# Record gathers of a graph kernel moved ahead of five waits of GpSimd

**Profile.** How to read it: one execution, slowest core, us unless ns; L and a number is a source line. 1 busy time by engine, 2 the same in 40 slices (tenths; PEclk the granted TensorE clock), 3 DMA queues, 4 the chain that set the end, 5 groups by cost and what they waited for, 6 DMA issues and landing times. The chain is left out here.

```text
span 3148.2 us, 17626 instructions
## 1 busy us (share of the span) xinstructions
PE 460.7 (15%) x3241; PEld 419.2 (13%) x3241; DVE 2329.0 (74%) x4677; ACT 185.8 (6%) x313; POOL 2261.4 (72%) x2225
## 2 busy tenths in 40 slices
PE   1100000000001002300000130200000003554555
PEld 1000000000001002300000130200000003454444
DVE  9887988898797558865878866795737415777778
ACT  0000000000000011001010000200100000111111
POOL 7777777777767677477475777777777777777770
PEclk9999999999999996655555565655555556676767
DMA  1223232222492242367343224003111034555553
GB/s 34 24 24 51 30 30 24 31 25 24 54 32 26 46 126 47 79 101 145 104 130 116 52 35 97 26 22 83 55 40 54 25 74 112 139 140 138 147 128 89
DMA packets 370989, 216.88 MB, mean 69 GB/s; under 512 B 257938, under 2 KB 329016, under 8 KB 370872
## 3 DMA queue, kind: packets, MB, share of 16 engines
q0 software_dynamic: 73968, 74.33, 14.0%
q1 hardware_dynamic: 206334, 76.90, 12.8%
q10 hardware_dynamic: 90570, 64.49, 8.8%
HBM read 130.49 MB, written 92.41 MB: 71 GB/s over the span
## 5 line engine op out<-in xcount | busy, mean ns | idle before, releaser
L979 POOL DMA_INDIRECT arena<-in_x_dram,arena x784 | 800.6, 1021 | 262.6 <-issue 256.3
L1174 POOL DMA_INDIRECT arena<-x_d,arena x392 | 412.7, 1053 | 126.6 <-issue 126.6
L1003 POOL DMA_INDIRECT arena<-rec_d,e_idx x341 | 347.9, 1020 | 103.9 <-issue 103.3
L1044 POOL DMA_INDIRECT x_d<-arena x325 | 321.9, 990 | 101.8 <-issue 101.5
L1017 POOL DMA_INDIRECT arena<-hist_d,arena x199 | 202.6, 1018 | 115.9 <-issue 59.1
L1509 PE MATMUL ps_all<-arena 128*128 128x128 f32 x1176 | 229.8, 382 | 166.4 <-DVEq L2785 166.4
L1509 PEld LDWEIGHTS ps_all<-arena 128*128 128x128 f32 x1176 | 220.5, 292 | 177.8 <-issue 167.9
L1384 PE MATMUL ps_all<-ident,arena 128*128 128x128 f32 x236 | 63.7, 432 | 828.1 <-DVEq L1591 828.1
L1943 DVE TENSOR_TENSOR ps_all<-arena,ps_all 128x640 f32<-128x640 f32 (+4 forms) x160 | 73.8, 513 | 115.7 <-DMA arena<-hist_d,arena 113.3
L1384 PEld LDWEIGHTS ps_all<-ident,arena 128*128 128x128 f32 x236 | 43.3, 218 | 847.6 <-DVEq L1591 847.6
L1011 POOL DMA_INDIRECT arena<-rec_d,arena x100 | 102.2, 1022 | 58.5 <-issue 30.2
(11 more groups left out here) (434 smaller groups left out, 2120.3 us busy)
## 6 DMA issues: line engine op xcount, KB each, us to landing
x_d<-arena ACTq DMA_DIRECT2D x48, 520.0 KB, 3.0
arena<-x_d SPq DMA_DIRECT2D x48, 520.0 KB
arena<-in_x_dram,arena POOLq DMA_INDIRECT x784
rec_d<-arena ACTq DMA_DIRECT2D x14, 896.0 KB, 10.8
arena<-in_x_dram ACTq DMA_DIRECT2D x48, 256.0 KB
out_dram<-arena ACTq DMA_DIRECT2D x48, 256.0 KB, 2.5
hist_d<-arena SPq DMA_DIRECT2D x9, 1120.0 KB, 9.7
arena<-m_d SPq DMA_DIRECT2D x196, 51.0 KB
```

What stands on the lines that cost most here:

```text
L979: nc.gpsimd.indirect_dma_start(hidden[h][:, c, a * C:(a + 1) * C], None, x, bass.IndirectOffsetOnAxis(ap=gx[:, a, g * GC + c:g * GC + c + ...
L1003: nc.gpsimd.indirect_dma_start(rec[:, REC_AT[k] + c, :], None, rec_d, bass.IndirectOffsetOnAxis(ap=e_idx[:, at:at + 1], axis=0), bounds_ch ...
L1044: nc.gpsimd.indirect_dma_start(x1_d[0:N], bass.IndirectOffsetOnAxis(ap=rec[:, c, 66:67].bitcast(I32), axis=0), rec[:, c, 0:XW], None, boun ...
L1174: nc.gpsimd.indirect_dma_start(got[h][:, c, :], None, x1_d[0:N], bass.IndirectOffsetOnAxis(ap=src_g[:, at:at + 1], axis=0), bounds_check=N ...
```

**Timings so far.**

- median of three runs (lowest to highest): 3143.45 us (3142.99 to 3146.95)
- profiled execution, its span: 3150.28 us, 3148.2 us
- GpSimd busy: 2261.4 us (72%), 2225 instructions
- VectorE busy: 2329.0 us (74%)
- record gathers of `records` (L1003): 341, 347.9 us busy, 103.9 us idle before them
- level records (L1011): 100, 102.2 us busy, 58.5 us idle before them
- history gathers (L1017): 199, 202.6 us busy, 115.9 us idle before them
- VectorE waiting for histories at L1943: 113.3 us, 3 times, longest 61.2 us

**Computes.**

```python
def l0(f, w, src, dst):                 # x, edge_weight
    for _ in range(10):
        up = maximum(f[dst] - f[src], 0.0) * sqrt(w)[:, None]
        f = f + maximum(segment_max(up, src, num_segments=N), 0.0)
    return f
def l1(feat, edge_attr, weight, bias, src, dst):
    msg = (feat * maximum(out_deg, 1.0)[:, None] ** -0.5)[src] + edge_attr
    agg = segment_sum(msg, dst, num_segments=N)
    return (agg @ weight) * maximum(in_deg, 1.0)[:, None] ** -0.5 + bias
x = layernorm(x + l0(x, edge_weight, src, dst))
x = layernorm(x + l1(x, edge_attr, weight, bias, src, dst))
```

**Change tried.** Five numbers and one list change: how many columns GpSimd fills in at each place, and of which class. In all 188 record gathers instead of 122 are issued between the BR records and the rest histories; 14 instead of 80 are left between those and the wait for `s_restd`. After the fifth block's histories the columns are AU instead of BU. The total stays 341.

```diff
             records(BR, 0, COLS_OF[BR])
             bu = [(BU, c) for c in range(COLS_OF[BU])]
-            fill_in(bu, 20)
+            fill_in(bu, 42)
             pool.wait_ge(s_full, 1)
             for g in range(len(LEVELS)):
                 level_records(g)
             pool.wait_ge(s_hist, HIST * 16)
             level_histories(0)
             level_histories(1)
-            fill_in(bu, 14)
+            fill_in(bu, 36)
             level_histories(2)
-            fill_in(bu, 12)
+            fill_in(bu, 16)
             for b in range(3):
                 pool.wait_ge(*block_stored(b))
             level_histories(3)
-            fill_in(early_au, 36)
+            fill_in(early_au, 47)
             pool.wait_ge(*block_stored(3))
             level_histories(4)
-            fill_in(bu, 20)
+            fill_in(bu, 27)
             pool.wait_ge(*block_stored(4))
             level_histories(5)
-            fill_in(bu, 20)
+            fill_in(early_au, 20)
             pool.wait_ge(*block_stored(5))
             pool.wait_ge(s_cfill, FILLED.index(6) + 1)
             for c in range(NRE):
                 ends_from_history(rest_in[:, c, :], rest_at[:, c:c + 1], s_cgot[0],
                                   CAPS[BR][0] + LEVEL_AT[REST])
             fill_in(early_au, len(early_au))
             fill_in(bu, len(bu))
             pool.wait_ge(s_restd, 1)
             fill_in(late_au, len(late_au))
```

**Effect.** The kernel needs nearly the same time, 0.15% more.

| | before | with the change |
|---|---|---|
| median of 17 runs each (lowest to highest) | 3146.08 us (3142.99 to 3147.96) | 3149.39 us (3146.89 to 3154.48) |
| ratio to before, 95% interval | | 1.0015 (1.0008 to 1.0022) |
| profiled execution, its span | 3150.28 us, 3148.2 us | 3154.48 us, 3152.5 us |

The kernel became slower, by a little that is clear of noise. Both profiled executions lie above the median of their kernel: before took 3150.28 us where its median is 3146.08, and the change 3154.48 us where its median is 3149.39. Their spans differ by 4.3 us. By the diff, the columns that are AU instead of BU come after the histories of the sixth block, which is the last.

The account below looks back on a forecast made before the run. VectorE's level rounds were taken to bound the kernel until the rest rounds end, then GpSimd's gapless issuing. VectorE's lag of near +3.9 us, against GpSimd some 3 us late, left about +1 us: 3144.5 us, range 3140.5 to 3150.

Parts of the forecast that it names:

- the 86 us moved into idle time: GpSimd before the rest histories: 66 record gathers fill waits of 83.7 us, returning as a new wait of about 80 us.
- 0.7 us from the third block: Third level block: 22 gathers take 28.7 us against a wait of 28.3, and about 0.7 us passes to VectorE.
- the end moves by about +1 us: End of the kernel: the last 56 gathers start within 1 us of before, so the time moves about +1 us.
- The lags of +0.7, +1.4, +2.5 and +3.9 us: GpSimd's histories, third to last block: fills overshoot their waits at about 1.30 us a gather; the last lag passes on whole.
- A history is used 3.0 us after the end of its last issue: Level blocks: VectorE uses a history 3.0 us after its last issue (1555.38 to 1558.37), having waited for it.
- GpSimd was only some 3 us late at the last 56 gathers: Before the change: these gathers began near 1886 us, VectorE passed the rest rounds at 1882.6, some 3 us earlier.
- The rest rounds as long as before: VectorE's rest rounds: with VectorE near +3.9 us they end near 1886.5 us, with no added length counted.
- contention: Every block: queued record gathers and larger transfers delay histories and x loads, 10 us on VectorE, 3151 us; slower chance 0.12.

**Why the prediction was right in its limit and wrong in its sizes.**

**The main cause.** The change makes GpSimd late at one wait that VectorE passes on. With 27 instead of 20 record gathers ahead of the last level block's histories, on top of what the earlier fills overshot, the histories started 6.2 us late (1732.87 against 1726.72 us) and VectorE waited 4.24 us for them. The last 56 record gathers may start only when VectorE's rest rounds are over. They started 5.0 us late, and all that follows on GpSimd with them. With this one fill put back to 20 in the change the kernel took 3146.0 us, against 3146.21 us before and 3149.39 us with the change. With this one fill made 31 in the kernel before, and nothing else changed, it took 3150.85 us (ratio 1.0016, where the change has 1.0015). With 34 instead of 27 in the change VectorE's wait grew by a further 8.6 us, and the kernel took 3158.54 us.

**Right: the 86 us moved into idle time bring nothing.** The prediction said that the wait for the end of the rest rounds takes back what is won, as a new wait of about 80 us. It was 86.6 us. With every fill cut so that GpSimd is in time everywhere, 52 gathers still moved, the kernel took 3145.26 us, ratio 0.9996 (0.9987 to 1.0005).

**Right in the place, by luck in a part.** The prediction had the third and the last block pass their lags on to VectorE, and the last one's is what the chip paid for. It counted 0.7 us from the third block towards the end. VectorE was 1.7 us late there, 0.6 us of it from the histories, and all of it was gone by the next load of x, for which VectorE waited 1.9 us less (5.10 against 7.01), and VectorE began the fifth block even with before (1696.71 against 1696.69 us). It was nevertheless 0.8 us late just before the last block's wait, and 0.6 us of that came from the fifth block's histories, for which it waited 0.58 us and had not waited before. So the size of that term was right and its source was not.

**Wrong: the end moves by about +1 us.** The median moved by 3.3 us, the ratio of the runs stands for 4.7 us, and the last 56 gathers of the profiled execution for 5.0 us. The forecast was for hardly any effect, and the effect is clear of noise. The step that failed is the last one. It had VectorE late by 3.9 us and GpSimd with some 3 us to spare, so that the last 56 gathers would start within 1 us of where they did. Instead VectorE's rest rounds ended 7.5 us late, GpSimd had 2.5 us to spare, and the last 56 gathers started 5.0 us late. (Of the 4.9 us between the forecast of 3144.5 us and the 3149.39 us measured, 2.6 us are the starting point, a median of three runs, 3143.45 us, where 17 runs gave 3146.08 us.) Four terms of the sum were off:

- *The lags of +0.7, +1.4, +2.5 and +3.9 us.* They were +2.3, +3.7, +5.1 and +6.2 us. Every gather had been priced at 1.30 us. The 36 ahead of the third block's histories took 48.4 us (1496.56 to 1544.93), 1.34 us each, some of them 1.1 to 1.3 us long without the 0.3 us between them, while VectorE ran level rounds. The trace of before has the same price at its own fill of 36 (1614.05 to 1662.05 us, 1.34 us each), so it could have been read there. The level records also started 0.9 us late, not 0.4 us, as VectorE finished the order later after a longer wait for x (5.78 against 4.31 us).
- *A history is used 3.0 us after the end of its last issue.* At the third block before it was; with the change it was 2.3 us there (1557.78 to 1560.10). At the last block it was 1.8 us with the change (1744.28 to 1746.05) and 1.2 us with 31 and with 34 gathers. So the histories there had some slack before, and of 6.2 us of lag 4.24 us became a wait. This error stood against the first.
- *GpSimd was only some 3 us late at the last 56 gathers.* It was 4.2 us behind VectorE's last instruction (1886.75 against 1882.55), but with the change 1.7 us pass between that instruction and the first gather (1890.09 to 1891.77), a term that the prediction put at nothing. The slack was 2.5 us.
- *The rest rounds as long as before.* They took 2.6 us more, since TensorE's first round took 5.06 instead of 4.27 us, at a mean granted clock of 0.50 instead of 0.62 in it, and the next ones were longer too, by ever less.

The sum with the measured terms: 0.76 us that VectorE was late, 4.22 us of wait, 2.56 us of longer rest rounds, less 2.52 us of slack, is 5.02 us, the lag of the last 56 gathers.

**Against: contention.** The strongest counter-case was that the record gathers slow loads and histories in every block, 10 us in all. With 59 of the 66 gathers still moved the time was that of before (interval 0.09%), so it is not that. A small effect of the kind is not ruled out, since GpSimd's 2.5 us of slack would hide it. VectorE was 1.0 to 3.1 us later at 1500 us than in the one profile of before in all five other profiles. It was 1.4 us later with 31 gathers in the last fill of the kernel before, where none is moved ahead of that point, so at least that much is variation and no effect of moved gathers.

**Open.** That the clock sets the length of a round is seen in all six kernels: the first round took 4.24 and 4.27 us at a mean granted clock of 0.62, 4.43 us at 0.59, 4.77 us at 0.55, and 5.06 us twice at 0.50. What decides when the clock rises was not isolated. It does not go with the lag: with 34 gathers TensorE idled 71.4 us and its first round took 4.24 us, with 27 it idled 62.7 us and took 5.06 us. By the Trainium skill, "TensorE: Matmul & The Clock Gate", Part 1: The HAM clock gate, the number of matmuls at the lower clock differs between runs of one kernel with the phase of the gate. The spread of the first round here is in line with it, though no kernel was profiled often enough to show it for one kernel alone. So the 2.6 us may belong to the profiled execution and not to the change. The kernel before hides up to 2.5 us of such a delay behind GpSimd's slack, and the change has none left to hide it.

**What to carry to other kernels.**

Work that is moved into an engine's idle time is worth only what the next hard wait of that engine lets through: before counting idle microseconds, look for the last wait that the moved work cannot pass, and how late the engine is there. A fill that ends after its wait is not neutral, since each gather past it delays what another engine needs next, by some 1.3 us. Whether that engine passes the delay on differs from place to place: here 5.1 us of lag cost it 0.6 us at the fifth block, and 6.2 us cost it 4.2 us at the last, where seven gathers more cost 8.6 us more. Leave a margin of two or three gathers, because a fill's own price drifts by a few per cent; with such margins no fill was late here.

**What the runs showed of the hardware.**

- An indirect gather on GpSimd costs 1.00 us and 0.30 us between two, with single ones of 1.1 to 1.4 us beside level rounds of VectorE. With 36 such gathers that was 48.4 us instead of the 46.9 us of the flat price.
- From VectorE's last instruction to GpSimd's first gather after a semaphore wait 1.7 us passed with the change (1890.09 to 1891.77), with the last fill at 20 (1885.00 to 1886.69) and with it at 34 (1896.30 to 1897.98). With it at 31 in the kernel before (1891.70 to 1892.53) and with every fill cut (1886.71 to 1887.54) 0.8 us passed. What decides between the two is not shown. Where 0.8 us pass, the slack of before would be 3.4 us.
- From the start of the last history gather (128 rows of 1,152 bytes) to its use by the waiting VectorE 2.8 us passed with the change (1743.28 to 1746.05) and 2.2 us with 34 gathers (1752.64 to 1754.86). By the Trainium skill, "DMA: Bandwidth & Descriptors", Anatomy of one DMA, a transfer on this path takes about 2.0 us and its bytes over 436 GB/s, which is an estimate of 2.3 us for 147,456 bytes. The last block lies near it. The third block was slower, 4.0 us in the kernel before (1554.38 to 1558.37) and 3.3 us with the change (1556.78 to 1560.10).
- The length of a burst of 22 matmuls goes with the granted clock in it: 4.27 us at a mean of 0.62, 5.06 us at 0.50. The clock had been 0.50 through the 58.6 and 62.7 us in which TensorE did nothing, and rose while the first round ran in the one case and after the second in the other.
- The last stage varies by itself. With the last fill at 20 the first scatter came at 1959.69 us, as before (1959.86), yet the span was 3143.9 us against 3148.2 us. Profiles of single executions can't settle a difference of 4 us here; marks inside them and medians can.
